# A quarter of keys and values projected in one place of each attention block, with the sums, waits and loads around it rearranged

### Which function is being tuned?

```python
# x: (4, 2048, 512), 16 heads of 32; three key columns are masked by a top-k of band_importance
q = (x @ Wq.T + bq).reshape(B, L, H, hd)      # k_, v alike
scores = einsum('bqhd,bkhd->bhqk', q, k_) / sqrt(hd) + bias[None, None, None, :]
ctx = einsum('bhqk,bkhd->bqhd', softmax(scores), v).reshape(B, L, D)
y = layernorm(x + ctx @ Wo.T + bo) * gamma + beta
x = layernorm(x + y)
xq = quantize_4_bits(x @ hadamard(512))
x = layernorm(x + xq @ ternary(weight).T)
```

### What was edited?

- The keys and values of a quarter are both projected after pair 2 (`QUARTER_PAIR`); the keys still go to `ps_z`, the values to the third bank of `ps_m`.
- In blocks 4 to 15 of a batch TensorE sums chunks 12 to 15, and no longer chunk 9, which GpSimd adds.
- At the end of a block: the sums of chunks 12 to 15, the transpose of the maxima, the sum of `acc`, and then the contexts of pairs 6 and 7. Before: context 6 with sums 12 and 13, the transpose, sums 14 and 15, the sum of `acc`, context 7.
- A unit is issued ahead of its score, not behind it. ScalarE copies the next queries after pair 1, not pair 0.
- The maxima go to `qst` in one DMA rather than two, ahead of the low part of the next queries.
- `batch_done`, in which all five engines waited for the last stores of a batch, is gone. In its place TensorE waits for the last uses of its banks, and ScalarE waits for the stores ahead of chunk 3 of the next batch.
- Tile 0 of the token part is loaded within the last block (into the second buffers of `hi` and `lo`), and the last quarter of the output projection's weights goes to row 23 of `rows`.

```diff
+def pe_sums(i):
+    return [12, 13, 14, 15] if i >= NQB else [9, 12, 13, 14, 15]
...
                 for c in (2 * p, 2 * p + 1):
                     for h in range(HG):
+                        u = HG * c + h
+                        if projects(i, last) and p == QUARTER_PAIR + 1 and u < UP * p + NMB and u % NMB == VALUE_BANK:
+                            pe.wait_ge(v_cp, (n >> 2) * NQB + (NQB + i % NQB + 1))
+                        if not (last and i == NBLK - 1):
+                            unit(u, n + 1, i + 1, (n >> 2) + 1 if i % NQB == NQB - 1 else None)
                         score(n, i, c, h, head=i == 0 and c == 0)
-                        if not (last and i == NBLK - 1):
-                            unit(HG * c + h, n + 1, i + 1, (n >> 2) + 1 if i % NQB == NQB - 1 else None)
...
-                    context(n, i, p - 1)
-                    if projects(i, last) and p == KEY_PAIR:
+                    if p < NP - 1:
+                        context(n, i, p - 1)
+                    if projects(i, last) and p == QUARTER_PAIR:
                         if i % NQB == 0:
                             pe.wait_ge(wkv_ld, (n >> 2) * 32 + 64)
                         pe.wait_ge(q_lo, n + 3)
                         keys_of((n >> 2) + 1, i % NQB, ps_z[:, :])
-                    if projects(i, last) and p == VALUE_PAIR:
-                        pe.wait_ge(k_lo, (n >> 2) * NQB + (NQB + i % NQB + 1))
-                        values_of(i % NQB, ps_z[:, :])
+                        pe.wait_ge(mred, (n + 1) * UNITS + UP * (p + 1))
+                        values_of(i % NQB, ps_m[:, VALUE_BANK, :])
+                for c in pe_sums(i):
+                    if c >= LATE_SUMS:
+                        chunk_sums(n, i, c)
                 if not (last and i == NBLK - 1):
                     maxima_to_rows(n + 1)
-                for c in PE_SUMS:
-                    if c >= NKC - 2:
-                        chunk_sums(n, i, c)
-                pe.wait_ge(padd, n * NADD + 2 * NADD)
+                pe.wait_ge(padd, added(n, i) + additions(i))
                 column_sums(acc, False, True).then_inc(zdone, 1)
+                context(n, i, NP - 2)
                 context(n, i, NP - 1)
...
@@ maxima (SyncE)
-                for r in range(2):
-                    row = qst[k % 2][RM0 + r:RM0 + r + 1].rearrange("p h x -> p (h x)")
-                    sp.dma_start(row.bitcast(F32), mrow[HG * NQB * r:HG * NQB * (r + 1), :].bitcast(F32)).then_inc(q_cur, 16)
+                both = qst[k % 2][RM0:RM0 + 2].rearrange("p h (q x) -> p (h q) x", x=P)
+                sp.dma_start(both.bitcast(F32), mrow[:].bitcast(F32)).then_inc(q_cur, 16)
...
@@ batch (SyncE)
                         if not (last and i >= NBLK - 2):
-                            queries(n + 2, (n >> 4) & (NB - 1), i + 2)
+                            queries(n + 2, i + 2)
                         if not (last and i == NBLK - 1):
                             maxima(n + 1, i + 1)
+                        if not (last and i >= NBLK - 2):
+                            low_queries(n + 2, i + 2)
...
@@ tokens (TensorE)
+                wait_alone(pe, c_y, b * NT + NT, passed)
+                wait_alone(pe, c_fo, b * NT + NT, passed)
...
-                batch_done(pe, c_st, b, passed)
...
@@ attend (ScalarE)
+                    if i == 0 and c == 14 // HG:
+                        for k in range(NST):
+                            act.wait_ge(c_st[k], (n >> 4) * (16 * stored_by(k, NT)) + 16)
...
@@ load_parameters (SyncE, in the last block of a batch)
+                wait_alone(sp, k_stk[1], ((n >> 4) * NG + NG + (0 if last else 1)) * (2 * NSTK), passed)
+                wait_alone(sp, cst, (n >> 4) * (NBLK * 16) + NBLK * 16, passed)
+                load_rows((n >> 4) & (NB - 1), 0)
+                load_context((n >> 4) & (NB - 1), 0)
```

More of the change, by code:

```diff
@@ L37 @@
 NSB, NMB = 3, 3
-PE_SUMS = [9, 12, 13, 14, 15]
 NP = NKC // 2
 UP = UNITS // NP
[L42 to L45, removed]
+QUARTER_PAIR = 2
+VALUE_BANK = NMB - 1
+LATE_SUMS = NKC - 4
 NT = L // P
@@ L52, with pool_sums, additions, addition_of @@
 PAR_SLOT = 4
+W_CHUNK = 11
 KEY_STEP = NT - 1
+def pe_sums(i):
+    return [12, 13, 14, 15] if i >= NQB else [9, 12, 13, 14, 15]
+def pool_sums(i):
+    return [c for c in range(NKC) if c not in pe_sums(i)]
+def additions(i):
+    return len(pool_sums(i)) - 1
+def addition_of(i, c):
+    return max(pool_sums(i).index(c) - 1, 0)
+def added(n, i):
+    return (n >> 4) * sum(additions(k) for k in range(NBLK)) + (additions(NBLK - 1) + sum(additions(k) for k in range(i)))
 def former_chunk(c):
@@ L97, in stored_by @@
     return len([i for i in range(t) if i % NST == k])
-def batch_done(eng, c_st, b, passed):
-    for k in range(NST):
-        wait_alone(eng, c_st[k], b * (16 * stored_by(k, NT)) + 16 * stored_by(k, NT), passed)
 def build(nc, x, xT, wT, bqkv, woT, w_ffn, band, gamma, beta, bo, had, out):
@@ L160, in build @@
         tQT = [rows[:, 22, :].bitcast(BF16)[:, t * D:(t + 1) * D] for t in range(2)]
-        tC = [hi[:, t, :].bitcast(F32) for t in range(2)]
-        tX = [lo[:, t, :].bitcast(F32) for t in range(2)]
+        tC = [hi[:, 1 - t, :].bitcast(F32) for t in range(2)]
+        tX = [lo[:, 1 - t, :].bitcast(F32) for t in range(2)]
         wo_sb = vst[:, 1].rearrange("p c d -> p (c d)").rearrange("p (g n) -> p g n", g=IC)
+        tW = [wo_sb[:, g, :] for g in range(IC - 1)] + [rows[:, 23, :]]
         gam, bet, bob = rows[:, 16, :], rows[:, 17, :], rows[:, 18, :]
@@ L285, in keys_quarter @@
             def keys_quarter(stage, b, s, t):
-                wait_alone(sp, vproj, stage * NQB + t + 1, passed)
                 if t < 2:
+                    wait_alone(sp, vproj, stage * NQB + t + 1, passed)
                     load_x(xk[:, t], batch_of(b, s * NQB), t + 2).then_inc(xk_ld[t], 16)
-                else:
-                    load_x(xk[:, t - 2], batch_of(b, (s + 1) * NQB), t - 2).then_inc(xk_ld[t - 2], 16)
                 wait_alone(sp, k_hi, stage * NQB + t + 1, passed)
@@ L309, in keys, with next_stage @@
                     keys_quarter(stage, b, s, t)
+                next_stage(stage, b, s)
+            def next_stage(stage, b, s):
+                for t in range(2):
+                    wait_alone(sp, vproj, stage * NQB + t + 3, passed)
+                    load_x(xk[:, t], batch_of(b, (s + 1) * NQB), t).then_inc(xk_ld[t], 16)
                 next_weights(s)
@@ L314, in next_weights, with queries, low_queries @@
                 load_w(wkv[:, 1], 2, (s + 1) % NG).then_inc(wkv_ld, 16)
-            def queries(f, b, k):
+            def queries(f, k):
                 sp.wait_ge(q_hi, f + 1)
+                stack(qst[k % 2], (hi[:, 0], hi[:, 0]), q_stk)
+            def low_queries(f, k):
                 sp.wait_ge(q_lo, f + 1)
-                stack(qst[k % 2], (hi[:, 0], hi[:, 0], lo[:, 0]), q_stk)
+                sp.dma_start(qst[k % 2][2 * HD:3 * HD].bitcast(F32), lo[:, 0].bitcast(F32)).then_inc(q_stk, 16)
             def next_queries(b, k):
@@ L348, in load_projection, with load_parameters @@
                 wait_alone(sp, pv, n * NKC + NKC + (g + 1) * (NKC // IC), passed)
-                sp.dma_start(wo_sb[:, g, :], woT[g * P:(g + 1) * P, :]).then_inc(c_par, 16)
-            def load_parameters(n):
+                sp.dma_start(tW[g], woT[g * P:(g + 1) * P, :]).then_inc(c_par, 16)
+            def load_parameters(n, last):
                 for g in range(IC - 1):
                     load_projection(n, g)
+                wait_alone(sp, k_stk[1], ((n >> 4) * NG + NG + (0 if last else 1)) * (2 * NSTK), passed)
+                wait_alone(sp, cst, (n >> 4) * (NBLK * 16) + NBLK * 16, passed)
+                load_rows((n >> 4) & (NB - 1), 0)
+                load_context((n >> 4) & (NB - 1), 0)
                 k = NKC - NPB + PAR_SLOT - NKC % NPB
-                if k in POOL_SUMS:
-                    wait_alone(sp, padd, n * NADD + NADD + ADD_OF[k] + 1, passed)
+                if k in pool_sums(NBLK - 1):
+                    wait_alone(sp, padd, added(n, NBLK - 1) + (addition_of(NBLK - 1, k) + 1), passed)
                 sp.dma_start(gam, gamma.partition_broadcast(P)).then_inc(c_par, 16)
@@ L360, in load_parameters, with load_last_projection, load_second_tile @@
                 sp.dma_start(bob, bo.partition_broadcast(P)).then_inc(c_par, 16)
[L362 to L365, removed]
+            def load_last_projection(n):
+                wait_alone(sp, pv, n * NKC + NKC + W_CHUNK + 1, passed)
+                wait_alone(sp, padd, added(n, NBLK - 1) + (addition_of(NBLK - 1, W_CHUNK) + 1), passed)
+                sp.dma_start(tW[IC - 1], woT[(IC - 1) * P:, :]).then_inc(c_par, 16)
+            def load_second_tile(b, last):
+                wait_alone(sp, k_stk[0], (b * NG + NG + (0 if last else 1)) * (2 * NSTK), passed)
                 wait_alone(sp, q_stk, (b * NBLK + NBLK + (0 if last else 2)) * NSTK, passed)
[L367 to L370, removed]
```

(74 more changed lines are left out.)

4 lines of the change are left out of this document (1 added, 3 removed).

### Where does the old version spend its time?

How to read it: one execution, slowest core, us unless ns; L and a number is a source line. 1 busy time by engine, 2 the same in 40 slices (tenths; PEclk the granted TensorE clock), 3 DMA queues, 4 the chain that set the end, 5 groups by cost and what they waited for, 6 DMA issues and landing times.

```text
span 4933.0 us, 84699 instructions
## 1 busy us (share of the span) xinstructions
PE 4724.2 (96%) x24536; PEld 2427.2 (49%) x24536; DVE 3299.1 (67%) x5886; ACT 2543.4 (52%) x4891; POOL 3420.8 (69%) x1167
## 2 busy tenths in 40 slices
PE   7999999999899999999979999999998999999997
PEld 4445455554444555455444455555545445455434
DVE  3776666666677666666667766666676766666737
ACT  1455555554455555555445555555545555555645
POOL 1687766776477777777738877777764887777885
PEclk8899999999999999999989999999999999999998
DMA  8113233333411333233441133323343123323112
GB/s 204 31 40 65 63 70 69 63 67 99 125 38 42 67 68 68 61 69 69 105 117 40 40 69 63 67 67 69 61 118 97 39 54 69 63 64 74 29 50 73
DMA packets 247838, 346.34 MB, mean 70 GB/s; under 512 B 16721, under 2 KB 102481, under 8 KB 247378
## 3 DMA queue, kind: packets, MB, share of 16 engines
q1 hardware_dynamic: 247378, 340.73, 30.0%
HBM read 205.33 MB, written 33.55 MB: 48 GB/s over the span
## 4 chain that ended last, share of the span: by engine, by line
PE 83%; issue 6%; POOL 4%; DMA 3%; DVE 2%; SPq 1%; ACT 1%; DVEq 0%; POOLq 0%; ACTq 0%
PE ps_m L507 23%; PE ps_s L522 21%; PE ps_o L545 17%; PE ps_z L527 6%; PE ps_z L494 4%; PE ps_z L468 3%; PE ps_z L462 3%; DMA qst<-mrow 1%; DVE umax L882 1%; POOL prob L1100 1%; POOL prob L1104 1%; PE ps_s L468 1%; PE ps_s L462 1%; POOL prob L1089 1%; POOL prob L1083 1%
## 5 line engine op out<-in xcount | busy, mean ns | idle before, releaser
L882 DVE TENSOR_REDUCE umax<-ps_m 128x1 f32<-128x512 f32 x4096 | 2495.1, 682 | 1020.0 <-PE ps_m L507 1019.7
L1074 POOL TENSOR_TENSOR acc<-acc,prob 128x2048 f32<-128x2048 f32 x576 | 2638.0, 4580 | 134.0 <-ACT prob L740 84.9
L740 ACT ACTIVATE prob<-ps_s 128x512 f32<-128x512 f32 x4096 | 2087.7, 619 | 704.8 <-PE ps_s L522 703.3
L507 PE MATMUL ps_m<-kst,qst 97*128 97x512 f32 x4096 | 1796.1, 441 | 18.3 <-DVE umax L882 15.7
L522 PE MATMUL ps_s<-qst,kst 99*128 99x512 f32 x4096 | 1738.7, 425 | 75.0 <-issue 34.5
L522 PEld LDWEIGHTS ps_s<-qst,kst 99*128 99x128 f32 x4096 | 776.1, 190 | 633.9 <-issue 380.3
L507 PEld LDWEIGHTS ps_m<-kst,qst 97*128 97x128 f32 x4096 | 780.9, 191 | 550.1 <-DVE umax L882 427.6
L545 PE MATMUL ps_o<-prob,vst 128*32 128x512 f32 x8192 | 1000.0, 600 | 0.0
L1058 POOL TENSOR_TENSOR obuf<-obuf,zinv 128x512 f32<-128x512 f32 x64 | 82.0, 1281 | 785.5 <-DVE zinv L894 785.5
L1074 POOL TENSOR_TENSOR acc<-prob 128x2048 f32<-128x2048 f32 x64 | 290.6, 4541 | 359.1 <-ACT prob L740 359.1
L894 DVE RECIPROCAL zinv<-ps_z 128x512 f32<-128x512 f32 x64 | 214.9, 3358 | 345.5 <-PE ps_z L527 345.5
(11 more groups left out here) (115 smaller groups left out, 2461.5 us busy)
## 6 DMA issues: line engine op xcount, KB each, us to landing
xk<-in_xT_dram SPq DMA_DIRECT2D x66, 1024.0 KB, 5.6
xq<-in_xT_dram SPq DMA_DIRECT2D x65, 1024.0 KB, 5.6
kst<-hi SPq DMA_DIRECT2D x128, 256.0 KB, 6.8
qst<-hi SPq DMA_DIRECT2D x128, 256.0 KB, 5.6
wq<-in_wT_dram SPq DMA_DIRECT2D x65, 256.0 KB, 5.8
kst<-lo SPq DMA_DIRECT2D x64, 256.0 KB, 5.7
qst<-lo SPq DMA_DIRECT2D x64, 256.0 KB, 6.8
ctxT_dram<-obuf SPq DMA_DIRECT2D x64, 256.0 KB, 2.4
```

Source lines behind the costliest of these rows:

```text
L507: nc.tensor.matmul(ps_m[:, u % NMB, :], qst[k % 2][0:RSTACK, h, qt * P:(qt + 1) * P], kst[k // NQB % 2][0:RSTACK, h, kb * QB:(kb + 1) * QB ...
L740: nc.scalar.activation(prob[:, c % NPB, h, :], ps_s[:, (i * HG * NKC + HG * c + h) % NSB, :], ACT.Exp, scale=SCALE).then_inc(ex, 1)
L882: nc.vector.tensor_reduce(umax[:, m, kb:kb + 1], ps_m[:, u % NMB, :], AX.X, ALU.max).then_inc(mred, 1)
L1074: nc.gpsimd.tensor_tensor(acc[:], a, prob[:, c % NPB], ALU.add).then_inc(padd, 1)
```

### What were the times without the change?

| | |
|---|---|
| time, median of 3 runs | 4933.66 us (4932.66 to 4935.23) |
| the profiled execution's own time | 4934.81 us |
| span in its trace | 4933.0 us |
| TensorE busy (PE) | 4724.2 us, 96% of the span |
| GpSimd busy (POOL) | 3420.8 us, 69% |
| VectorE busy (DVE) | 3299.1 us, 67% |
| ScalarE busy (ACT) | 2543.4 us, 52% |
| chain that ended last | PE 83%, issue 6%, POOL 4%, DMA 3%, DVE 2% |
| mean granted TensorE clock | 0.98 of full speed |

### What did the forecast say?

TensorE, 96% busy, was taken to bound the attention blocks. From 4934 us came off 41 (sum), 36 (between batches), 38 (block ends) and 12 (token part), plus 9 (values' copy): 4816, stated as 4812 us, range 4765 to 4860.

### Faster or slower?

New time over old: 0.9836, so faster.

The changed kernel takes 4854.15 us (median of 4 runs, 4851.21 to 4854.98) against 4934.44 us: a ratio of 0.9836, 95% interval 0.9824 to 0.9848. The profiled span falls from 4933.0 to 4853.2 us.

What follows compares the result with a forecast made beforehand.

Steps and rivals of the forecast that it cites:

- one column sum less on TensorE: Chunk 9's sum goes to GpSimd in 12 of 16 blocks: 0.86 us each, 48 of them give 41 us.
- That just fits: GpSimd's one more addition, 4.64 us, ends at 57.9 us; the sum of acc is wanted some 59 us into the block.
- slower side: GpSimd's additions stretch to 5.5 us, 48 blocks lose 355 us, time near 5171 us; chance of slower by over 0.2% 0.06.
- the forecast 38: At a block's end, hiding the wait for the maxima and the earlier sum of acc: 0.6 us on each of 64 blocks.
- The other half of the term: At a block's end, the earlier sum of acc lets VectorE's reciprocal end before the next units; within the 38 us.
- the forecast 36: Between batches, three times, the wait for the stores goes from 16.6 us idle: about 12 us each, 36 us.
- some 4 us of issue: Between batches, the part of TensorE's 16.6 us idle that probably stays after the wait for the stores goes.
- where 12 were forecast: Token part: earlier load hides the 21.3 us wait for the context tile, but GpSimd's normalising comes next; about 12 us.
- 9 us lost to the copy of the values: Merged projections: same time in one place, but the third unit's wait for the values' copy takes 0.2 us in 44 blocks.

### Why was the prediction right in its direction and 42 us too low?

The forecast was 4812 us, within 4765 to 4860; it is 4854 us. Faster was right; the gain was 80 us where 122 were forecast. The 4812 itself is 4 us below the forecast's own sum, 4816, without a reason given. That the time stayed inside the range is partly luck: the last four blocks, the block ends and the gaps between batches brought some 55 us less than forecast, and the token part and the merged projections some 18 us more. Term by term:

**The main cause: one column sum less on TensorE in the projecting blocks, 39 us.** The forecast took 0.86 us for each of 48 blocks, 41 us. With that sum put back in every block, the 44 blocks that project took 0.89 us more each, 39.2 us in all, than with it put back in the last four alone. The size was right; the count was not, which is the next point.

**"That just fits" was read from one kind of block and applied to all: 24 us lost.** This step, on GpSimd, failed: its additions, ending 57.9 us into a block, were set against the 59 us at which a projecting block of 66 us wants their sum. In the 44 projecting blocks that holds: the last addition ends 58.0 to 58.5 us after the block's first unit, the sum begins at 59.8 to 59.9 us, and no wait for `acc` shows. But the rule of the change is by block number, and the last four blocks of the run project nothing: before, they took 54.4 to 59.2 us each, so they want the sum some 7 to 12 us earlier, and they got the eleventh addition, 4.58 us, all the same. The trace of the kernel before showed the difference: with ten additions the last one ended 9.3 to 10.1 us ahead of the sum in a projecting block, and 2.4, 2.5, 0.7 and 0.1 us ahead of it in these four. They grew from 229.4 to 253.4 us; with chunk 9 back on TensorE there and nowhere else they took 231.2 us and the kernel 4834.8 us. The forecast's slower side was that GpSimd doesn't fit because its additions stretch; it did not fit in 4 blocks, without their stretching.

**At a block's end one wait gave way to a longer one, and VectorE's earlier start paid for it: some 16 us of the forecast 38.** The forecast held that the maxima set the restart, and that sending them ahead of the low part of the queries was a gain; it put 0.6 us on each of 64 blocks from one wait of 1.19 us. In the trace of the kernel before the waits for the maxima come to 22.8 us, in 24 waits only. What the forecast missed is that the first unit, which now stands ahead of the first score, needs that low part, and that SyncE's issue order put it behind the wait for ScalarE's copy of the maxima: it went out 3.4 us ahead of the last context's end and not 7.2 us, and TensorE waited for it 57 times, 36.9 us. With the low part sent ahead of the maxima again, and all else as changed, both waits are down to 1.8 and 1.9 us and the kernel took 4817.0 us: this one step of order cost 37 us. The other half of the term came true: with the sum of `acc` earlier, VectorE's reciprocal ends 0.6 us ahead of a projecting block's first unit and not 1.0 us behind it, and the first eight units and scores take 4.25 us and not 4.77 us, in a block without projections not 5.00 us. That is 32 us in the 56 blocks; how much of it is the earlier sum and how much the unit ahead of the score was not tried alone. Net, and with all that isn't told apart here, a block without projections gained 0.2 us (2.5 us over 12) and a projecting one 0.30 us (52.3 us over 44, less the 39.2 us of the sum).

**Between batches: 29.6 us of the forecast 36, and not only by the wait.** TensorE's idle time fell from 16.6, 17.8 and 12.8 us to 8.3, 8.3 and 1.1 us. With only the wait for the last stores put back on TensorE it was 15.2, 15.2 and 8.1 us, so 20.8 us are the wait, and 8.8 us remain with it in place. In that run the last store landed 7.2, 7.3 and 6.7 us behind the last projection and not 12.3, 11.6 and 11.9 us, and TensorE went on 8.0, 7.9 and 1.4 us after it and not 4.3, 6.2 and 0.9 us; why that became longer is not shown. The first batch's store landed 4.17 us after its issue and not 8.52 us. That this is because 1 MB of x is no longer ahead of it fits, but was not tried alone. The Trainium skill's page DMA: Bandwidth & Descriptors (section Two DMAs through the same engine are not ordered) says that descriptors within one queue of one DMA engine start in order; the two landing times agree with that. The forecast let some 4 us of issue stay, as the 4.3 us behind the first landing before; the jump back in the loop leaves 8.3 us, and 1.1 us where there is no jump. Block 0 of the next batch gave back 2.2 us.

**The token part: 21 us, where 12 were forecast.** Its three parts before the last fell by 15.4 us and the last by 5.8 us. TensorE's wait for the first context tile, 21.3 us over four batches, is gone, and 4.3 us remain for the second tile; GpSimd's first addition in the token part now comes 3.0 us after the block's last context in the first three and not 4.6 to 4.7 us. In the first 30 us of the three parts the mean granted clock was 0.89 before and 1.00, 0.94 and 1.00 after, which the forecast did not count; no run tells its share. The token parts vary by several us between runs of kernels that don't differ there (469 to 478 us for the three), so the sizes are rough.

**Projecting in one place is worth nothing by itself, and costs nothing.** Forecast was 9 us lost to the copy of the values; with the values back after pair 4, and VectorE's low part of the keys moved back with them, the blocks stayed at 65.0 us and the time was 4857.0 us. Two differences cancel there: in one place the projections take 7.03 us of a block and not 6.73 us, and the eight units and scores behind the keys 4.32 us and not 4.64 us. Moving the values alone cost 57 us, 4911.4 us, because the low part then stood right behind the keys, and VectorE began on the next units 2.1 us after TensorE, not 0.5 us. The change had moved the two together, and the values' matmuls cover the low part.

The differences of the stretches add up: -39.2 for the sum, -13.1 and -2.5 for the rest of the blocks with and without projections, +24.0 for the last four blocks, -29.6 and +2.2 between batches, -21.2 for the token parts, -0.4 for the first block are -79.8 us, the difference of the two spans.

### What carries over to other kernels?

A slack is read in each kind of block that a rule covers, the exceptional last ones above all: an engine that just fits a block of 66 us binds one of 55 us. When two transfers are swapped, look for the wait that stands between them in the issuing program: what moves behind it is late by that wait, not by the length of the other transfer. And when work is moved, its dependants on other engines must be moved with it, or taken back with it in an experiment, or the run measures their misplacement.

### What did the runs show of the hardware?

- Where TensorE's program jumps back to the start of its loop, the next batch's first matmul comes 8.3 us after the last one before; at the third batch's end, where the program runs straight on, it comes after 1.1 us. The transfers' view of the changed kernel from 1319 to 1328 us, around the first jump, shows packets of the queues for instructions:

```profile
q14 instruction: 2, 0.02, 1.4%
q8 instruction: 1, 0.02, 1.3%
```

  They come within 0.3 us, as three do at the second jump; over the whole span such packets come one in some 10 us (457 in all). From 3686 to 3690 us, around the end without a jump, there are none. The Trainium skill's page Runtime: NRT & Kernel Launch (section Instruction fetch mechanics) says that a taken branch whose target isn't in the engine's window forces a fetch by DMA before execution goes on; the trace agrees, with 7.1 us more idle time where there is a jump. With the wait for the stores put back TensorE went on 8.0 and 7.9 us after the landing at the two jumps and 1.4 us after it without one, so this time was not hidden behind the wait that stands ahead of the jump. Its length is not fixed: in the kernel before it was 4.3 and 6.2 us after the landing, and why it was shorter there is not shown.
- TensorE's clock after the idle time, by the view of stretches (stretch: us; busy us and instructions of PE, PEld, DVE, ACT, POOL; granted clock, DMA share, GB/s), after the first batch and after the third:

```profile
1327.20:1331.00 3.80, 3.80 (x8) 2.63 (x9) 2.50 (x4) 2.48 (x4) 0.00 (x0) 0.50 1.07 381
3688.90:3692.00 3.10, 2.12 (x7) 1.19 (x7) 2.70 (x9) 2.23 (x3) 0.00 (x0) 0.95 1.07 128
```

  After 8.28 us without work the granted clock was 0.50, the level of 1.2 GHz, and units and scores followed each other by 0.43 us; after 1.15 us it was 0.95 at first, and they did so by 0.24 us. But the low level came there too, only later: from 3692.0 to 3698.4 us it was 0.50. Over the three whole blocks behind the idle times the mean was 0.93, 0.94 and 0.95, and they took 62.2, 61.3 and 62.6 us. So the block behind the short idle time was no faster for it.
- The same 256 KB of low queries took 6.72 us to land when issued right behind two transfers of the high part, and 3.85 us when issued 3.6 us after them (5.7 to 6.9 us and 3.9 to 4.1 us over the two runs). Issued 6.8 us ahead of the next block's first unit it was just in time, issued 3.9 us ahead it made the unit 0.55 us late.
